# A causal attention block on one core: 64-row transposed scores with half masks, and another order of the first loads

## What was changed

In the attention steps, the transposed scores and the maxima beside them use only the 64 rows of the head's slot. Their masks are two products of 64 rows, one for each half of the 128 mask rows, with `ident_h` and `hidden_h`. The order of the maxima alternates between the two row halves (`place_of`). The maxima ahead of the steps keep 128 rows, with an order of their own from `place_of`. At the start, three small constants (`NORM`) are loaded and waited for apart from the other first weights, the setup work on GpSimd and VectorE is reordered, waits are put later, and the late weights are issued by ScalarE after the first stack has landed.

```diff
-TURN = (0, 3, 1, 2)
+TURN = ((0, 3, 1, 2), (3, 0, 2, 1))
+def place_of(i):
+    r, k = i % R, i // R
+    return r, k // T, TURN[r][k % T]
...
-            sp.wait_ge(in_first[0], 16 * len(FIRST))
-            for name in REST:
-                sp.dma_start(w[name][:], dram[name]).then_inc(in_rest[0], 16)
...
+            for k, (r, (by, sign)) in enumerate(itertools.product(range(R), enumerate((-1, 1)))):
+                to = hidden_h[SLOT * r:SLOT * r + SLOT, by, :, :]
+                pool.wait_ge(setup_pool[0], 6 + k)
+                pool.affine_select(out=to, in_=to, compare_op=ALU.is_ge, fill=NEG, base=0,
+                                   pattern=[[-sign * SLOT, 2], [sign, P]], channel_multiplier=-sign)\
                     .then_inc(setup_pool[0], 1)
-            pool.wait_ge(in_first[0], 16 * len(FIRST))
+            pool.wait_ge(in_norm[0], 16 * len(NORM))
+            pool.wait_ge(setup_pool[0], SETUP_POOL - 2)
...
                 if not b:
-                    norm0(after)
+                    root0(after)
+                    pool.memset(a_bd[:, :, :, :], 0.0).then_inc(setup_pool[0], 1)
+                    pool.memset(coarse[:, 2 * P - BLOCK:2 * P], 0.0).then_inc(setup_pool[0], 1)
+                    pool.wait_ge(in_first[0], 16 * len(FIRST))
+                    with_bias(after)
                     return
...
+            for name in NORM:
+                act.dma_start(w[name][:], dram[name]).then_inc(in_norm[0], 16)
             for name in FIRST:
...
-            act.wait_ge(in_first[0], 16 * len(FIRST))
-            act.wait_ge(setup_pool[0], SETUP_POOL)
...
+                if not moe:
+                    act.wait_ge(*nth(stack_in[0], b, 16 * STACK_DMAS[0]))
+                    for name in REST:
+                        act.dma_start(w[name][:], dram[name]).then_inc(in_rest[0], 16)
...
+            def weights():
+                dve.wait_ge(in_first[0], 16 * len(FIRST))
+                dve.tensor_copy(ident_b[:, :], w["ident"][:, :]).then_inc(setup_dve[0], 1)
+                dve.wait_ge(setup_pool[0], 5)
+                for r, half in itertools.product(range(R), range(2)):
+                    rows = slice(SLOT * r, SLOT * r + SLOT)
+                    dve.tensor_copy(ident_h[rows, half, SLOT * half:SLOT * half + SLOT], w["ident"][rows, rows])\
+                        .then_inc(setup_dve[0], 1)
+                for name in ("gate", "up", "down"):
+                    dve.tensor_copy(w_f[name][:, :], w_int[name]).then_inc(setup_dve[0], 1)
...
                 if not b:
                     stats0(after)
                     norm0(after)
+                    weights()
...
-            def scores_q(b, a, g, i):
-
-                r, cc, t = i // (SOFT // R), i // T % (GH // R), TURN[i % T]
+            def scores_q(b, a, g, i, beside):
+
+                r, cc, t = place_of(i)
                 c = g * GH // R + cc
                 k = product(b, "smax", a, g, i)
-                pe.matmul(psum[:, k, 0:(t + 1) * P], qs[:, C * r + c, t * P:(t + 1) * P],
-                          ks[:, c, 0:(t + 1) * P], start=True, stop=True)
-
-                pe.matmul(psum[:, k, t * P:(t + 1) * P], ident_b[:, :], hidden[:, 0, :], start=False, stop=True,
-                          skip_group_check=True).then_inc(*ends(b, "smax", a, g, i))
+                rows = slice(SLOT * r, SLOT * r + SLOT) if beside else slice(0, P)
+                pe.matmul(psum[:, k, 0:(t + 1) * P], qs[rows, C * r + c, t * P:(t + 1) * P],
+                          ks[rows, c, 0:(t + 1) * P], start=True, stop=True)
+                if not beside:
+                    pe.matmul(psum[:, k, t * P:(t + 1) * P], ident_b[:, :], hidden[:, :], start=False, stop=True,
+                              skip_group_check=True).then_inc(*ends(b, "smax", a, g, i))
+                    return
+                for half in range(2):
+                    n = t * P + SLOT * half
+                    ins = pe.matmul(psum[:, k, n:(t + 1) * P], ident_h[rows, half, :],
+                                    hidden_h[rows, 0, half, SLOT * half:P], start=False, stop=(half == 1),
+                                    skip_group_check=True)
+                ins.then_inc(*ends(b, "smax", a, g, i))
...
                 for r in range(R):
-                    pe.matmul(psum[:, k + r, 0:N - kb * P], ks[:, c, kb * P:(kb + 1) * P],
-                              qs[:, C * r + c, kb * P:N], start=True, stop=True)
-                for r in range(R):
-                    ins = pe.matmul(psum[:, k + r, 0:P], ident_b[:, :], hidden[:, 1, :], start=False, stop=True,
-                                    skip_group_check=True)
+                    rows = slice(SLOT * r, SLOT * r + SLOT)
+                    pe.matmul(psum[:, k + r, 0:N - kb * P], ks[rows, c, kb * P:(kb + 1) * P],
+                              qs[rows, C * r + c, kb * P:N], start=True, stop=True)
+                for half in range(2):
+                    n = SLOT * (half + 1)
+                    for r in range(R):
+                        rows = slice(SLOT * r, SLOT * r + SLOT)
+                        ins = pe.matmul(psum[:, k + r, 0:n], ident_h[rows, half, :], hidden_h[rows, 1, half, 0:n],
+                                        start=False, stop=(half == 1), skip_group_check=True)
                 ins.then_inc(*ends(b, "st", a, g, i))
...
-                scores_q(b, a, g, i)
+                scores_q(b, a, g, i, n >= AHEAD[a])
...
-            pe.wait_ge(in_first[0], 16 * len(FIRST))
-            pe.wait_ge(setup_pool[0], SETUP_POOL)
-            pe.wait_ge(setup_dve[0], SETUP_DVE)
+            pe.wait_ge(in_norm[0], 16 * len(NORM))
...
-FIRST = ["qk0", "ident", "v0", "gate", "up", "rope0", "o0", "down", "bo", "neg_half", "eps"]
-REST = [k for k in RESIDENT if k not in FIRST]
+NORM = ["eps", "neg_half", "ident"]
+FIRST = ["qk0", "v0", "gate", "up", "rope0", "o0", "down", "bo"]
+REST = [k for k in RESIDENT if k not in NORM + FIRST]
```

More of the change, by code:

```diff
@@ L30 @@
+import itertools
 from contextlib import ExitStack
@@ L452, in build @@
         ident_b = sb("ident_b", [P, P], BF16)
-        hidden = sb("hidden", [P, 2, P], BF16)
+        hidden = sb("hidden", [P, P], BF16)
+        ident_h = sb("ident_h", [P, 2, P], BF16)
+        hidden_h = sb("hidden_h", [P, 2, 2, P], BF16)
         x_sb = sb("x_sb", [P, T, D])
@@ L527, in build @@
         setup_dve = sem("setup_dve")
+        in_norm = sem("in_norm")
         in_first = sem("in_first")
@@ L729, in _ @@
             pool.memset(v_aug[:, :, :, :], 1.0).then_inc(setup_pool[0], 1)
-            pool.memset(a_bd[:, :, :, :], 0.0).then_inc(setup_pool[0], 1)
-            pool.memset(coarse[:, 2 * P - BLOCK:2 * P], 0.0).then_inc(setup_pool[0], 1)
-            pool.memset(hidden[:, :, :], 0.0).then_inc(setup_pool[0], 1)
+            pool.memset(hidden[:, :], 0.0).then_inc(setup_pool[0], 1)
+            pool.memset(hidden_h[:, :, :, :], 0.0).then_inc(setup_pool[0], 1)
+            pool.memset(ident_h[:, :, :], 0.0).then_inc(setup_pool[0], 1)
             pool.wait_ge(setup_pool[0], 5)
-            for k, sign in enumerate((-1, 1)):
-                pool.affine_select(out=hidden[:, k, :], in_=hidden[:, k, :], compare_op=ALU.is_ge, fill=NEG,
-                                   base=0, pattern=[[sign, P]], channel_multiplier=-sign)\
+            pool.affine_select(out=hidden[:, :], in_=hidden[:, :], compare_op=ALU.is_ge, fill=NEG,
+                               base=0, pattern=[[-1, P]], channel_multiplier=1).then_inc(setup_pool[0], 1)
+            for k, (r, (by, sign)) in enumerate(itertools.product(range(R), enumerate((-1, 1)))):
[3 more added lines that the diff above has]
+                                   pattern=[[-sign * SLOT, 2], [sign, P]], channel_multiplier=-sign)\
                     .then_inc(setup_pool[0], 1)
-            pool.wait_ge(in_first[0], 16 * len(FIRST))
+            pool.wait_ge(in_norm[0], 16 * len(NORM))
+            pool.wait_ge(setup_pool[0], SETUP_POOL - 2)
             def inverse_root(b, i, done, k, src, eps):
@@ L746, in inverse_root, with root0, with_bias @@
                     .then_inc(done[0], 1)
-            def norm0(b):
+            def root0(b):
                 pool.wait_ge(*nth(stats0_done, b, 2 * T))
                 inverse_root(b, 0, rstd0_done, 0, mv[0][:, :, 1], 0)
+            def with_bias(b):
                 pool.wait_ge(*nth(xn_done, b, T))
@@ L943, in junction @@
                     act.wait_ge(*fill(after, "v0"))
+                    if not b:
+                        act.wait_ge(setup_pool[0], SETUP_POOL)
+                        act.wait_ge(setup_dve[0], SETUP_DVE)
                     act.activation(v_aug[:, :, :, 0:HD0],
@@ L1157, in _ @@
                 dve.memset(scratch[:, 8 + k:9 + k], 0.0).then_inc(s, 1)
[L1158 to L1162, removed]
             def norm_stats(b, k, src):
@@ L1223, in row_maxima @@
             def row_maxima(b, a, g, i):
-                t = TURN[i % T]
```

(11 more changed lines are left out.)

## The computation

```python
def _attention(x):                       # block 0; block 1's inner attention has the same form
    q, k, v = heads(x @ Wq.T), heads(x @ Wk.T), heads(x @ Wv.T)
    q, k = _rope(q), _rope(k)
    scores = einsum('bhqd,bhkd->bhqk', q, k) * SCALE + add_mask      # causal
    attn = softmax(scores, axis=-1)
    return einsum('bhqk,bhkd->bhqd', attn, v) @ Wo.T + bo

xn = _layernorm(x)
x = x + _L0_attn_ref(xn, ...) + _L0_ffn_ref(xn, ...)
xn = _layernorm(x)
x = x + _L1_attn_ref(xn, ...) + _L1_ffn_ref(xn, ...)
return x
```

## Baseline

| | us |
|---|---|
| median of 3 runs | 1017.32 (1016.02 to 1018.58) |
| the profiled execution's own time | 1020.44 |
| its span in the trace | 1018.0 |
| TensorE busy | 892.7 (88%) |
| VectorE busy | 554.2 (54%) |
| ScalarE busy | 464.7 (46%) |
| GpSimd busy | 171.2 (17%) |
| mean granted TensorE clock | 0.963 of full speed |

### Profiler output for the unedited kernel

How to read it: one execution, slowest core, us unless ns; L and a number is a source line. 1 busy time by engine, 2 the same in 40 slices (tenths; PEclk the granted TensorE clock), 3 DMA queues, 4 the chain that set the end, 5 groups by cost and what they waited for, 6 DMA issues and landing times.

```text
span 1018.0 us, 22840 instructions
## 1 busy us (share of the span) xinstructions
PE 892.7 (88%) x9320; PEld 544.2 (53%) x9368; DVE 554.2 (54%) x1533; ACT 464.7 (46%) x842; POOL 171.2 (17%) x327
## 2 busy tenths in 40 slices
PE   4388689899999979899999989889999998989787
PEld 2145356556554656557454646646554555656554
DVE  4372326664684535673776344665668253665344
ACT  1145266544336457653325556654314646645221
POOL 3000253201000145300000133500000025410000
PEclk9799589999999999999999999999999999999799
DMA  7400010000400020000400010000220011000000
GB/s 270 127 2 18 9 36 3 3 2 13 52 1 2 1 70 3 3 2 2 63 1 2 2 48 24 3 2 2 38 26 2 2 31 31 3 2 2 0 1 11
DMA packets 22744, 23.30 MB, mean 23 GB/s; under 512 B 5233, under 2 KB 21489, under 8 KB 22129
## 3 DMA queue, kind: packets, MB, share of 16 engines
q1 hardware_dynamic: 20192, 19.42, 8.6%
q10 hardware_dynamic: 2448, 2.43, 0.8%
HBM read 9.26 MB, written 1.05 MB: 10 GB/s over the span
## 4 chain that ended last, share of the span: by engine, by line
PE 54%; POOL 13%; issue 13%; DVE 12%; ACT 3%; DMA 2%; ACTq 1%; SPq 0%; POOLq 0%; DVEq 0%
PE psum L1619 10%; PE psum L1529 8%; PE psum L1495 6%; DVE maxima L1229 5%; PE psum L1514 5%; PE psum L1632 4%; PE psum L1568 3%; POOL s L826 3%; PE psum L1517 2%; POOL kT L806 2%; POOL rot L806 2%; POOL probs L806 2%; POOL qT L806 2%; DVE wide L1327 2%; PE psum L1498 2%
## 5 line engine op out<-in xcount | busy, mean ns | idle before, releaser
L1229 DVE TENSOR_REDUCE maxima<-psum 128x1 f32<-128x128 f32 (+3 forms) x512 | 230.1, 484 | 98.9 <-PE psum L1498 97.4
L896 ACT ACTIVATE probs<-psum 128x1024 f32<-128x1024 f32 (+3 forms) x256 | 174.0, 705 | 164.9 <-PE psum L1517 163.7
L1495 PE MATMUL psum<-ks,qs 128*128 128x128 bf16 (+3 forms) x512 | 146.9, 311 | 36.1 <-DVE maxima L1229 15.0
L1619 PE MATMUL psum<-hT,w_w 128*128 128x512 f32 x256 | 124.8, 611 | 3.8 <-DVE wide L1327 3.4
L1514 PE MATMUL psum<-qs,ks 128*128 128x256 bf16 (+3 forms) x512 | 109.9, 300 | 8.0 <-ACT probs L896 3.4
L1495 PEld LDWEIGHTS psum<-ks,qs 128*128 128x128 bf16 x512 | 49.5, 98 | 118.8 <-DVE maxima L1229 74.8
L1498 PE MATMUL psum<-hidden,ident_b 128*128 128x128 bf16 x512 | 109.3, 222 | 0.0
L1529 PE MATMUL psum<-probs,v_aug 128*12 128x512 f32 (+3 forms) x1024 | 93.1, 436 | 0.0
L1051 ACT ACTIVATE a_bd<-sT 32x256 f32<-32x256 f32 x192 | 78.7, 410 | 2.1
L743 POOL TENSOR_TENSOR var_eps<-mv,w_eps 128x4 f32<-128x4 f32 x8 | 1.6, 203 | 463.2 <-DVE mv L1171 463.2
L1762 PE MATMUL psum<-xn1T,w_qkv 128*128 128x512 f32 x128 | 73.7, 686 | 5.0 <-DVE x L1143 3.9
(11 more groups left out here) (153 smaller groups left out, 1233.7 us busy)
## 6 DMA issues: line engine op xcount, KB each, us to landing
w_w<-in_w SPq DMA_DIRECT2D x3, 1024.0 KB, 9.6
qs<-parts SPq DMA_DIRECT2D x48, 64.0 KB
ks<-parts SPq DMA_DIRECT2D x36, 64.0 KB
w_qkv<-in_qkv SPq DMA_DIRECT2D x1, 1536.0 KB, 6.9
qs<-parts SPq DMA_DIRECT2D x48, 32.0 KB
ks<-parts SPq DMA_DIRECT2D x48, 32.0 KB
x_sb<-in_x SPq DMA_DIRECT2D x4, 256.0 KB, 3.5
qs<-m_hi SPq DMA_DIRECT2D x64, 2.0 KB
```

Of the source, the lines that this page charges most:

```text
L896: act.activation(probs[:, n % P_RING, :, 0:width], psum[:, k:k + R, 0:width], ACT.Exp, scale=(1.0 / HD0, 1.0 / HD1 ** 0.5)[a])\
L1229: dve.tensor_reduce(maxima[:, g % 2, at:at + 1], s, AX.X, ALU.max)\
L1495: pe.matmul(psum[:, k, 0:(t + 1) * P], qs[:, C * r + c, t * P:(t + 1) * P], ks[:, c, 0:(t + 1) * P], start=True, stop=True)
L1619: ins = pe.matmul(psum[:, k + i, :], w[("w1", "w3")[i]][:, e, fc * P:(fc + 1) * P], hT[:, :], start=True, stop=True)
```

## On the chip

New time over old: 1.0043, so close to no change.

The kernel after takes 1022.36 us (1021.56 to 1024.11, 4 runs), before 1017.47 us: a ratio of 1.0043, interval 1.0031 to 1.0056, so 4.9 us slower. The profiled executions differ less (span 1019.7 against 1018.0, own times 1021.56 and 1020.44), since the one of before lay 3 us above its median.

The account below looks back on a forecast made before the run. TensorE was taken to bound the attention steps, busy 9.1 to 9.9 of every 10 us. From 1017.3 us, 17.5 for attention and 9 for the start gave 990.8, said as 991; range 973 to 1006.

Parts of the forecast that it names:

- The start, forecast -9: At the kernel's start: 3 us gained by the norm waiting less and 6 us by the stack's last key transfer.
- the stack's last key transfer takes 8.41 us beside the late weights; alone it should need 2: At the start: without the late weights beside it this transfer should need 2 us, 6 us gained.
- The late weights' issues then lie under the early maxima: At the start: the late weights, issued later, would have their issues lie under the early maxima; no separate size given.
- 3 us gained by the norm: At the start: the norm no longer waits until 9.4 us for the last of the first weights, 3 us gained.
- The attention steps, forecast -17.5: In the attention steps: 23 us gained on scores, less half of 7 us for maxima and some 2 us for layout switches.
- The halves overlap: In attention scores: two 64-row halves run side by side, 384 columns less a step, 41 us over 256 steps.
- Six loads set the pace: In attention steps with 128 columns: six weight loads for four set the pace; about 55% of the saving, 23 us, counted.
- the maxima and the switches of row layout: In attention: 64 more mask columns for maxima cost 7 us, half hidden; layout switches around transposes and endings some 2 us.

## Review

### Why the prediction was wrong

The prediction was 991 us, 26 us less than before: 17.5 from the attention steps and 9 from the start. The kernel took 1022.36 us against 1017.47 before, 4.9 us slower. The main cause is the start: the late weights, moved behind the first batch's stack, delay attention 0 of that batch by 6.45 us (first exponential at 65.79 instead of 59.34 us): the stack lands 2.4 us later and the first rows of maxima take 3.5 us longer to land. The new start in an otherwise old kernel measured 1024.37 us, ratio 1.0058 to before; with the late weights alone put back where they were, the changed kernel took 1012.19 us, ratio 0.9939. The second cause is a half-clock stretch of TensorE in attention 1, which gave back much of what the cheaper products saved.

**The start, forecast -9, measured +6.5 at attention 0 and +5.9 over the kernel: the sign was wrong.**

- The step "the stack's last key transfer takes 8.41 us beside the late weights; alone it should need 2" took contention for the cause of a wait that had none in it. In the trace of before, the last late weight is issued at 19.2 us and lands 12.4 us later, at 31.6, and the 8.41 us begin only at 35.28:

```profile
L718 SPq DMA_DIRECT2D w_numbers<-in_numbers x1: 648/648/648, 19.2 to 19.2; - x1
DMA to landing us min/median/max: 12.4/12.4/12.4
```

  In those 8.41 us the DMA engines moved 107 GB/s, 0.9 MB: the last transfer waited behind some 13 others of its own stack, of 64 KB each (24 of them, 1.5 MB, make a stack). The 1.68 us that I had taken for the price of one was that of a transfer of 2 KB. With the late weights moved away, the same wait took 12.29 us and ended at 46.1 us instead of 43.7, for the stack now ran at 67 GB/s. Three stretches in which the stack was alone, in the kernel after, in that of before, and in the kernel after with the late weights put back, where the last of them landed at 33.7 us (us, busy times, clock, DMA share, GB/s):

```profile
32.00:40.00 8.00, 0.00 (x0) 0.00 (x0) 0.69 (x1) 0.60 (x1) 0.00 (x0) 0.60 0.57 67
32.00:40.00 8.00, 0.00 (x0) 0.00 (x0) 0.69 (x1) 2.08 (x3) 0.00 (x0) 0.69 0.56 122
34.00:40.00 6.00, 0.00 (x0) 0.00 (x0) 0.69 (x1) 1.64 (x3) 0.00 (x0) 0.50 0.55 161
```

  So the stack was slower without the late weights ahead of it, not faster. Why is open. The second batch's stack, in the kernel before, also ran alone at 66 to 71 GB/s (between 260 and 272 us), which could have been read: at that rate 1.5 MB take some 23 us. The DMA share of 0.57 stands for about nine of sixteen engines at work. The Trainium skill, DMA: Bandwidth & Descriptors, section "Why a DMA increments its semaphore by 16 and not by 1", says that a DMA is spread over the largest number of engines up to sixteen that divides the slowest dimension of both sides; the destination here begins with 8 rows, and the share agrees roughly, but no run changed that shape, and with the share the same at 161 GB/s it does not explain the rate.
- "The late weights' issues then lie under the early maxima" was true of the issues, not of the bytes. The late weights kept the DMA engines busy just as the first rows of maxima were sent, from 57.6 us on:

```profile
56.00:64.00 8.00, 3.21 (x24) 1.34 (x22) 5.27 (x15) 1.49 (x2) 0.00 (x0) 0.81 1.00 414
```

  The rows landed in 5.19 us instead of 1.68, and with the late weights put back it was 1.68 us again. The Trainium skill, DMA: Bandwidth & Descriptors, section "Queues, rings and completion order", has each DMA engine alternate between queues packet by packet; that a small transfer on one queue waits behind big packets on the other agrees with the 5.19 us.
- "3 us gained by the norm" was gained at the norm, whose inverse root is taken at 8.93 us instead of 12.10, but the stack's first transfer was issued only 1.8 us earlier, at 20.3 us instead of 22.1. It bought nothing: with the norm first and the late weights put back, attention 0 began at 59.30 us, and before at 59.34.

**The attention steps, forecast -17.5: the overlap right, the size two thirds at full clock, and most of that lost to the clock.**

- "The halves overlap" was right: two 64-row products of 128 columns are busy 0.23 us together (one: 0.22), and a step of 128 columns starts 0.15 us after the one before instead of 0.23. Before, such a step streamed 512 columns in 0.23 us; at that rate the 320 of now would take an estimated 0.144 us. The Trainium skill, TensorEngine Tiling (Array Packing), Key Properties, says that different tiles can load weights and multiply in parallel; the trace agrees, 0.15 us for two products and four masks with six weight loads.
- "Six loads set the pace" was wrong: a step with all six starts 0.15 us after the last, close to the estimated 0.144 of its columns alone. The traces point to the partners instead, though no run made one of them faster: with maxima beside, VectorE rose to 8.5 us busy of 10 and TensorE's longer waits for it from 0.2 to 0.9 us a group, and without them ScalarE's exponentials fill 5.26 of 7.00 us and the waits for them rose from 0.3 to 0.8. At full clock the first three groups took 26.90 us instead of 28.42 in attention 0 (300.85 to 327.75), the last group 0.43 less if it is like the third; in attention 1, in the run with the doubled pairs, three groups took 34.73 instead of 35.85. Over four batches that is an estimated 4 x (1.52 + 0.43 + 1.12) = 12.3 us of the 17.5. What of this belongs to the scores and what to the maxima and the switches of row layout, which the sum priced apart, no run separates.
- The sum priced every saved microsecond of TensorE at the clock of before. After the change TensorE is busy 1.39 and 1.30 of two stretches of 2 us at the head of attention 1, where it had been busy 1.58 and 1.87, and the granted clock falls from 1.00 to 0.50 there (1.2 GHz instead of 2.4): group 0 of attention 1 took 12.85, 14.47, 14.49 and 15.85 us instead of 12.42 each, 8 us in all. When each pair of products was made twice there, with no other edit, the group took 12.00 us in three of four batches, the clock stayed at 1.00 in these, and the kernel took 1015.82 us instead of 1022.36. More work was faster, so the clock, and not the 64-row layout or VectorE, is what took the gain. Against those 12.00 us the group lost 9.7 us in the four batches, and group 0 of attention 0 in the last batch another 1.3 (11.03 instead of 9.70): of the 12.3 us hardly more than one is left by this rough sum, near the 1.5 to 2 us by which the changed kernel is faster than the new start alone.

Where the half-clock stretches fall depends on the rest of the kernel. With the late weights put back, doubling the pairs gave nothing more (1013.55 against 1012.19 us, their ranges overlap): the stretches had moved, some into attention 0. The two losses therefore can't be added as fixed prices: the attention form is worth 5.9 us with the late weights in their old place and 2 at most in the new. What decides exactly where the clock falls stays open: with group 0 of attention 1 back in the 128-row form TensorE was busy 3.11 of the 4 us ahead and the clock fell, and with the pairs doubled it was busy as long and the clock stayed.

### What to carry to other kernels

Before a transfer is called delayed by its neighbour, look when the neighbour's last byte landed, and find the same transfer elsewhere in the trace with no neighbour. The wait for the last of many transfers is that of the whole queue: divide all its bytes by their rate. A neighbour that is moved away still has to be loaded, and its bytes can land on the next small transfer that others wait for. On a nearly full TensorE, shorter products are worth at most what its partners can follow, and the stage can fall to half the clock after the change: compare the granted clock of the same stage before and after, not only the busy time. Time two edits together as well as apart, since their clock losses do not add.

### What the runs showed of the hardware

- More work on TensorE in one stage made a kernel 6.5 us faster (1015.82 against 1022.36), by keeping the granted clock at 1.00 there in three of four batches.
- The same 24 stack transfers, by 1 KB rows and with no other load beside them, ran at 67 GB/s in the kernel after, and at 122 and 161 GB/s in two kernels in which the load of the late weights had ended just before, each time at a DMA share of 0.55 to 0.57. In the kernel after the stack began 1.8 us earlier than before (20.3 against 22.1 us) and ended 2.4 us later. What sets the rate stays open.
